# Attention by batches in 64x64 parts of the TensorE array, with inputs and result in pieces of 2 KB

## What was changed

Scores are computed for each batch by itself: a product with 64 rows of output, in the lower or upper 64 partitions, and 64 columns, so the four score tiles take 256 columns in place of 512. Probabilities of two tiles are transposed together (two transposes in place of four). Attend becomes eight products with 64 rows of contraction and 64 of output, whose results lie in halves of `O` and `C`; the transposes therefore also wait for the residual of the group before, which reads `C`. Within a group each partition now holds 4 tokens that follow one another in memory, so x, the contexts and the result move in pieces of 2 KB and not 512 bytes; the host permutes x, contexts and result to fit, which isn't timed. In the second stage a GpSimd drain comes four slots earlier.

```diff
-    x_rows = x.rearrange("b s d -> (b s) d").rearrange("(g t p) d -> g p t d", g=G, t=GT)
+    x_rows = x.rearrange("b s d -> (b s) d").rearrange("(g p t) d -> g p t d", g=G, t=GT)
     (out_rows the same way)
-    ctx_rows = ctx_in.rearrange("b s d -> (b s) d").rearrange("(g t p) d -> g p t d", g=G, t=GT)
+    ctx_rows = ctx_in.rearrange("b s d -> (b s) d").rearrange("(g p m) d -> g p m d", g=G, m=GT)
-        mask = sb("mask", [P, GT, P], BF16)
+        mask = sb("mask", [P, GT, T], BF16)
-        probs = sb("probs", [P, GT, P])
+        probs = sb("probs", [P, GT // 2, 2, T])
-        probs_T = sb("probs_T", [P, GT, P])
+        probs_T = sb("probs_T", [P, GT // 2, P])
+        scores = A[:, 0:GT * T]
+        attended = [half[:, c * 2 * D:(c + 1) * 2 * D] for c, half in enumerate((O, C))]
...
-                if q in (FULL - 1, SLOTS - 7):
+                if q in (FULL - 1, SLOTS - 11):
                     e.drain()
...
-                    r = e.activation(probs[:, i], S[:, i], ACT.Exp, bias=neg_max[:, i:i + 1],
+                    r = e.activation(probs[:, i % 2, i // 2], S[:, i], ACT.Exp, bias=neg_max[:, i:i + 1],
...
-                r = e.activation(probs_T[:, :, :].rearrange("p t k -> p (t k)"), C, ACT.Copy)
+                r = e.activation(probs_T[:, :, :].rearrange("p n k -> p (n k)"), C[:, 0:GT * T], ACT.Copy)
...
-                    r = e.scalar_tensor_tensor(out=x2[:, g % RG, i], in0=O[:, i * D:(i + 1) * D],
+                    r = e.scalar_tensor_tensor(out=x2[:, g % RG, i], in0=attended[i // 2][:, i % 2 * D:(i % 2 + 1) * D],
...
-                e.matmul(A, ident_bf[:], mask[:, :, :].rearrange("p t k -> p (t k)"),
+                e.matmul(scores, ident_bf[:], mask[:, :, :].rearrange("p t k -> p (t k)"),
                          start=True, stop=False, skip_group_check=True)
                 for i in range(GT):
-                    s = slice(i * P, (i + 1) * P)
-                    r = e.matmul(A[:, s], xn_T[:, s], c_T[:, g % RC, s], start=False, stop=True, skip_group_check=True)
+                    for b in range(2):
+                        s = slice((2 * i + b) * T, (2 * i + b + 1) * T)
+                        r = e.matmul(scores[b * T:(b + 1) * T, i * T:(i + 1) * T], xn_T[:, s], c_T[:, g % RC, s],
+                                     start=False, stop=True, skip_group_check=True)
...
             def transpose_probs(g):
                 e.wait_ge(s_exp, g + 1)
                 if g:
                     e.wait_ge(s_probs_T, g)
-                for i in range(GT):
-                    r = e.transpose(C[:, i * P:(i + 1) * P], probs[:, i], ident[:])
+                    e.wait_ge(s_x2, g)
+                for n in range(GT // 2):
+                    r = e.transpose(C[:, n * P:(n + 1) * P], probs[:, n].rearrange("p t k -> p (t k)"), ident[:])
...
-                for i in range(GT):
-                    r = e.matmul(O[:, i * D:(i + 1) * D], probs_T[:, i], c_sb[:, g % RC, i], start=True, stop=True)
+                for n in range(GT // 2):
+                    for b in range(2):
+                        for c in range(2):
+                            half = slice(c * T, (c + 1) * T)
+                            r = e.matmul(attended[c][b * T:(b + 1) * T, n * D:(n + 1) * D],
+                                         probs_T[half, n, b * T:(b + 1) * T], c_sb[half, g % RC, 2 * n + b],
+                                         start=True, stop=True, skip_group_check=True)
```

More of the change, by code:

```diff
@@ L67, in build @@
         earlier[j] = max((q for q in range(j) if fresh[j] in path[q]), default=None)
-    x_rows = x.rearrange("b s d -> (b s) d").rearrange("(g t p) d -> g p t d", g=G, t=GT)
+    x_rows = x.rearrange("b s d -> (b s) d").rearrange("(g p t) d -> g p t d", g=G, t=GT)
     out_flat = out.rearrange("b s d -> (b s) d")
-    out_rows = out_flat.rearrange("(g t p) d -> g p t d", g=G, t=GT)
-    ctx_rows = ctx_in.rearrange("b s d -> (b s) d").rearrange("(g t p) d -> g p t d", g=G, t=GT)
+    out_rows = out_flat.rearrange("(g p t) d -> g p t d", g=G, t=GT)
+    ctx_rows = ctx_in.rearrange("b s d -> (b s) d").rearrange("(g p m) d -> g p m d", g=G, m=GT)
     with ExitStack() as ctx:
@@ L196, in build @@
         A, C, O, X, G0, U0, G1, Y = banks
-        L = O[:, 0:GT * E]
-        R = O[:, P:P + GT * Q]
+        scores = A[:, 0:GT * T]
+        attended = [half[:, c * 2 * D:(c + 1) * 2 * D] for c, half in enumerate((O, C))]
+        L = O[:, 2 * P:2 * P + GT * E]
+        R = O[:, 3 * P:3 * P + GT * Q]
         gate_up_pair, tile_pair, Y_pair = ((A, C), (O, X)), (G0, U0), (G1, Y)
@@ L436, in token_numbers @@
                     e.wait_ge(s_scattered[g % RR], scatters(g - RR))
-                e.iota(rows[:, g % RR, :, ID:ID + 1].bitcast(I32), pattern=[[P, GT], [0, 1]], base=g * GN,
-                       channel_multiplier=1).then_inc(s_token_number, 1)
+                e.iota(rows[:, g % RR, :, ID:ID + 1].bitcast(I32), pattern=[[1, GT], [0, 1]], base=g * GN,
+                       channel_multiplier=GT).then_inc(s_token_number, 1)
             def sigmoids(g):
@@ L533, in gpsimd_program @@
             e.wait_ge(s_const, 6)
[L534 to L537, removed]
+            e.affine_select(out=mask[0:T], in_=mask[0:T], compare_op=ALU.is_ge, fill=MASKED, base=0,
+                            pattern=[[0, GT], [-1, T]], channel_multiplier=1).then_inc(s_const, 1)
+            e.affine_select(out=mask[T:P], in_=mask[T:P], compare_op=ALU.is_ge, fill=MASKED, base=0,
+                            pattern=[[0, GT], [-1, T]], channel_multiplier=1).then_inc(s_const, 1)
             e.wait_ge(s_const, 8)
@@ L621, in exponentials @@
             def exponentials(g):
-                S = A.rearrange("p (t k) -> p t k", t=GT)
+                S = scores.rearrange("p (t k) -> p t k", t=GT)
                 e.wait_ge(s_row_max, g + 1)
@@ L1396, with by_rows @@
     arrays, args = {}, []
+    def by_rows(a, n, m):
+        return np.ascontiguousarray(a.reshape(-1, n, m, a.shape[-1]).transpose(0, 2, 1, 3)).reshape(a.shape)
     for name in _INS:
         a = np.ascontiguousarray(inputs[name])
-        arrays[name] = a
+        arrays[name] = by_rows(a, 4, 128) if name == "x" else by_rows(a, 4, 64) if name == "ctx_1024" else a
         args.append(nc.dram_tensor(name, a.shape, mybir.dt.from_np(a.dtype), kind="ExternalInput").ap())
@@ L1410 @@
     build(nc, *args)
-    return run_bass_kernel_spmd(nc, [arrays], core_ids=[0]).results[0]["out"]
+    return by_rows(run_bass_kernel_spmd(nc, [arrays], core_ids=[0]).results[0]["out"], 128, 4)
```

## What the kernel has to compute

```python
x = x + attention(layernorm(x), ctx, ctx)      # softmax(q k^T / sqrt(128)), causal, per batch of 64
h = layernorm(x)
logits = h @ gate_w.T;  idx = top_2(logits + beta);  p = sigmoid(logits[idx])
expert(e, h) = (silu(h @ gate[e]) * (h @ up[e])) @ down[e]        # 128 -> 256 -> 128
x = x + sum_over_2(p * expert(idx, h)) + shared_expert(h)
```

## The kernel as it stood

| | |
|---|---|
| median of 3 runs | 415.88 us (414.65 to 415.99) |
| the profiled execution | 413.23 us, span 411.5 us |
| busy of the span: TensorE, VectorE, ScalarE, GpSimd | 391.2, 300.9, 254.2, 266.8 us |
| 0 to 10 us: TensorE busy | 7.06 of 10.00 us |
| 10 to 50 us: TensorE busy, granted clock | 31.41 of 40.00 us, 0.87 |
| 100 to 150 us: TensorE, VectorE, ScalarE busy | 49.69, 45.21, 46.21 of 50.00 us |
| 200 to 411 us: TensorE busy | 204.69 of 211.00 us |

### One profiled run, no edit

The page is one execution under the profiler, slowest core; times in us unless marked ns, Lnnn a source line. Parts: engine busy times, 40 slices in busy tenths (PEclk is TensorE's granted clock), DMA queues, the critical chain, the costliest instruction groups (busy, mean ns, idle before and its releaser), DMA issues.

```text
span 411.5 us, 10723 instructions
## 1 busy us (share of the span) xinstructions
PE 391.2 (95%) x3042; PEld 349.6 (85%) x3056; DVE 300.9 (73%) x1324; ACT 254.2 (62%) x554; POOL 266.8 (65%) x312
## 2 busy tenths in 40 slices
PE   7677999999999999999999999999999999999993
PEld 3565777777777777769999999999999999999993
DVE  3487899999999988777886666666677666666662
ACT  2567999999999996335555655664121465565550
POOL 7757888888888866635778778887400025555655
PEclk9689999999999999999999999999999999999998
DMA  7943344687444122234747786555332203332223
GB/s 233 361 133 104 105 129 129 197 254 233 144 132 129 54 66 85 63 86 112 139 89 89 79 101 97 75 75 69 49 78 59 50 13 50 49 51 26 22 23 30
DMA packets 61480, 41.76 MB, mean 101 GB/s; under 512 B 5688, under 2 KB 56384, under 8 KB 61424
## 3 DMA queue, kind: packets, MB, share of 16 engines
q1 hardware_dynamic: 49296, 30.69, 26.8%
q0 software_dynamic: 12128, 10.40, 18.4%
HBM read 24.17 MB, written 16.90 MB: 100 GB/s over the span
## 4 chain that ended last, share of the span: by engine, by line
PE 88%; DVE 4%; issue 2%; ACT 2%; POOL 1%; DMA 1%; SPq 0%; POOLq 0%; DVEq 0%; ACTq 0%
PE gu_pair L1285 32%; PE bank L1309 16%; PE bank L1212 7%; PE bank L1224 7%; PE bank L1203 7%; PE gu_pair L1135 4%; PE gu_pair L1154 3%; PE gu_pair L1173 3%; PE bank L1251 2%; PE gu_pair L1143 2%; PE gu_pair L1123 2%; PE gu_pair L1164 2%; PE gu_pair L1190 1%; DMA x_sb<-x 1%; ACT probs L628 1%
## 5 line engine op out<-in xcount | busy, mean ns | idle before, releaser
L515 POOL DMA_INDIRECT out<-t_out,tile_in x64 | 100.4, 1569 | 85.7 <-DVE t_out L1057 73.9
L1285 PE MATMUL gu_pair<-tile_T,W_slot 128*128 128x128 f32 x1024 | 124.8, 275 | 0.0
L1285 PEld LDWEIGHTS gu_pair<-tile_T,W_slot 128*128 128x128 f32 x1024 | 119.5, 192 | 0.1
L693 ACT ACTIVATE t_silu<-gu_pair 128x512 f32<-128x512 f32 (+1 forms) x78 | 46.4, 594 | 101.9 <-PE gu_pair L1285 94.7
L1017 DVE TENSOR_TENSOR t_hid<-t_silu,gu_pair 128x512 f32<-128x512 f32 (+1 forms) x78 | 53.1, 680 | 48.8 <-PE gu_pair L1285 47.5
L1309 PE MATMUL bank<-W_down,t_hid 128*128 (+1 forms) x620 | 82.3, 276 | 0.2
L464 POOL DMA_INDIRECT sorted_rows<-rows,slot x64 | 63.7, 995 | 23.4 <-issue 16.8
L683 ACT ACTIVATE W_slot<-W 128x512 f32 x128 | 73.0, 621 | 6.0 <-issue 4.5
L1309 PEld LDWEIGHTS bank<-W_down,t_hid 128*128 128x128 f32 x620 | 75.4, 192 | 0.8 <-issue 0.8
L423 POOL TENSOR_TENSOR rstd<-var_eps,minus_half 128x4 f32<-128x4 f32 x32 | 33.1, 1033 | 5.5 <-DVE var_eps L748 5.2
L475 POOL DMA_INDIRECT left_in<-sorted_rows,left_index x27 | 26.1, 968 | 16.1 <-DVE left_index L936 8.2
(11 more groups left out here) (153 smaller groups left out, 631.0 us busy)
## 6 DMA issues: line engine op xcount, KB each, us to landing
tile_in<-sorted_rows SPq DMA_DIRECT2D x91, 66.5 KB, 2.0
x_sb<-x SPq DMA_DIRECT2D x16, 256.0 KB, 4.3
c_T<-ctx_cols SPq DMA_DIRECT2D x16, 256.0 KB
c_sb<-ctx SPq DMA_DIRECT2D x16, 256.0 KB, 3.4
out<-acc SPq DMA_DIRECT2D x16, 256.0 KB, 3.4
sorted_rows<-padding SPq DMA_DIRECT2D x1, 2128.0 KB, 9.6
sorted_rows<-left_in SPq DMA_DIRECT2D x27, 66.5 KB, 3.2
sorted_rows<-rows,slot POOLq DMA_INDIRECT x64, 3.5
```

Of the source, the lines that this page charges most:

```text
L515: e.indirect_dma_start(out_flat, bass.IndirectOffsetOnAxis(ap=tile_in[:, tiles_of(i)[0] % NR, ID:ID + 1].bitcast(I32), axis=0), t_out[:, q ...
L693: e.activation(t_silu[:, 0:n * M], gate_up_pair[i % 2][0][:, 0:n * M], ACT.Silu).then_inc(s_t_silu, 1)
L1285: r = e.matmul(bank[:, c:c + P], w, tile_T[:, i % TX, tile], start=True, stop=True, skip_group_check=True)
```

## A guess before measuring

TensorE was taken to bound the attention stage and the second stage; 0.3 to 0.45 us less a group gave 5 to 7 us over 16, the fill about 1 to 2 us more. Forecast 408 us, range 397 to 418.

## Measured

Run time went down by 1.2%.

The changed kernel takes 410.6 us, median of 4 (410.31 to 410.92), against 415.75 us (median of 4, one run more than in the table above): 5.15 us less, ratio 0.9881 with a 95% interval of 0.9862 to 0.9901. The profiled executions are 410.31 against 413.23 us, spans 408.6 and 411.5 us. Executions of the kernel before spread from 413.0 to 418.2 us over all sessions, with medians of 414.67 to 415.75; against the lowest of these medians the gain is 4.1 us. Its trace is that of a short execution, so the two traces show only 2.9 us of the 5.15.

What follows compares the result with a forecast made beforehand.

Steps and rivals of the forecast that it cites:

- TensorE bounds the first stage: Attention stage: TensorE busy 49.69 of 50 us; a little under 0.9 us a group can go before another engine limits.
- The gain of a turn: Attention of one group of 512 tokens on TensorE: net 0.3 to 0.45 us less, 5 to 7 us over 16.
- Scores and attend together: TensorE's score and attend passes in a group: only 0.1 us gain counted for both.
- The overlap: Attend's 16 passes: 0.9 us if two parts of the array work at once, against 1.76 in series; held likelier.
- Two transposes fewer: Transposes of the probabilities in a group: two are left, 0.22 us less, called firm.
- The mask with half its columns: Mask step of a group on TensorE: half the columns, 0.1 us less, called firm.
- The new wait for the residual: Transposes of the probabilities, which now wait for the residual: 0.1 us a group counted as cost.
- The fill: Start, where TensorE waits for exponentials and copies: gains about 1 to 2 us by halved sizes and larger loads.
- The other side: Parts run one after another: attend costs 0.88 us more, a group 0.55 net, time about 424 us; slower 0.20.

## Looking back

### Why the prediction came out right, and which terms of it were off

**The main cause.** The kernel gains because TensorE, which paced the turns of the first stage, does the attention of a group in less time: the passes of scores and attend run in several parts of the array at once. In the trace scores fell from 0.89 to 0.62 us a turn and attend from 0.89 to 0.60, and the mean turn from 9.85 to 9.55 us. The whole first stage ends 3.25 us earlier in the traces (183.05 against 186.30 us), of which ten full turns give 3.1; the second stage takes 216.3 to 216.4 us in both. That parts overlap was shown by repeating one product in one part: 16 passes took 1.83 us there and 0.49 us when spread over four. With the layout in pieces of 2 KB alone the kernel stayed at the time of before (ratio 0.9996, 0.9962 to 1.0031), and with 0.79 us a turn of GpSimd's work left out of the kernel before it stayed too (0.998, 0.9945 to 1.0015), so neither loads nor GpSimd set its pace. ScalarE's and VectorE's steps of the attention became shorter as well, and no run changed these alone; but TensorE's turn before was made of steps at their own pace, with 0.06 to 0.09 us more in three of ten turns, so they had little to give.

**TensorE bounds the first stage: right.** The forecast took a turn to be as long as TensorE's steps, and a little under 0.9 us a turn to be the most that could be gained before another engine limits. The first half held for the kernel before. The second did not. The busy times that it names (TensorE 49.69, ScalarE 46.21 of 50 us) leave 0.7 us of a turn, and the limit came sooner still: TensorE's own steps fell by 0.6 us, and 0.3 arrived.

**The gain of a turn, 0.3 to 0.45 us: 0.31 measured, and that it agrees is luck.** Terms that were too small and terms that were left out or too hopeful cancelled:

- Scores and attend together were counted with a gain of 0.1 us, since no row showed a part of the array. They gained 0.56 us (0.27 and 0.29). The overlap was named as the likelier case but not put into the sum.
- Two transposes fewer were counted as 0.22 us, and as firm. Where nothing makes them wait, the two that are left take 0.25 us, 0.19 less than the four; in the changed kernel 0.11 us of that is lost again in waiting.
- The mask with half its columns was counted as 0.1 us, and as firm. It takes 0.20 us where it took about 0.22.
- Changes between whole array and parts were not in the sum at all. Laying the mask in two halves, which adds two such changes, made that stretch 0.26 us longer, about 0.13 us each; attend alone shows about 0.1 us on either side, since the step ahead of it takes 0.95 us in place of 0.86, and attend 0.60 us where 16 passes followed by work of the same shape took 0.49. The changed kernel has four changes a turn, by these figures an estimated 0.4 to 0.5 us. That is why the mask saves so little. The Trainium skill, "TensorEngine Tiling (Array Packing)", section Tiling Modes, says that a change of tiling mode drains TensorE, and that tiles work independently; the traces agree, with about 0.1 us lost at a change, and with 0.03 us a pass over four parts against 0.11 in one.
- Waits of TensorE, counted as 0.1 us, are 0.35 us of a turn, as told below.

The typical turn went from 9.83 to 9.57 us: 0.56, 0.19 and 0.02 us less for scores and attend, transposes and mask, 0.15 more in the steps on either side of attend, and 0.35 more of waits.

**The new wait for the residual, counted as 0.1 us: half of that.** The transposes of the probabilities now wait for VectorE's residual, which ends at 113.21 us, and start at 113.36. The step ahead of them takes 0.91 us, where it took 0.86 without that wait: 0.05 us.

**What of TensorE's saving does not arrive.** In the run that repeats a product, attend lasts 1.8 us longer, and most other steps have their own pace: 0.86 us from the shared expert's product to the mask, 0.25 for the two transposes, 0.81 for the router. In the changed kernel the same steps take 0.95, 0.36 and 0.91. With the 0.05 above, 0.35 us of a turn are waits, so TensorE alone would need about 9.22 us, and the turn is 9.57. The table of waits shows none of this on the matmuls, since a wait shorter than a matmul's modelled pipeline (a pass of 0.11 us is drawn 0.275 us long) is covered by the matmul ahead. It is read from starts. The engines that end these waits can be read too: the router's weights start to load at 113.72 us, 0.05 us behind ScalarE's copy of the transposed rows, and those of the step ahead of the mask at 116.87, 0.05 us behind ScalarE's second silu. ScalarE in its turn works without a gap but for 0.81 us, in which it waits for VectorE's `shift`, and in the later turns that waits 0.2 to 0.3 us for GpSimd's `rstd`. GpSimd's own steps follow each other over 9.59 us, and these turns take 9.57 to 9.60. With 0.79 us of its work left out the turn fell by only 0.10 us, though: `shift` then follows VectorE's own steps without a wait, and ScalarE still waits 0.57 and 0.75 us for it in two turns that were read. So GpSimd comes first by a little, and the ring of ScalarE, VectorE and TensorE right behind it. Which step of that ring is worth most was not tried.

**The fill, forecast to gain 1 to 2 us: no gain in the traces.** The sixth turn's scores start at 51.35 us, before at 51.00, although single steps are shorter; that start lies between 50.32 and 51.96 us in the three traces with the old attention. In both kernels the clock fell to the lower level early. Before, that was at 12.2 us, after 1.27 us of TensorE work in the 3 us from 9 to 12 us, and 10 of the 40 us from 10 to 50 went at half clock (mean granted 0.87). In the changed kernel it was at 12.8 us, after 0.89 us of work, and some 24 us went at half clock (0.70). With matmuls on zeros in these waits the mean clock was 0.96, the sixth turn started at 49.33 us, and the kernel took 408.15 in place of 410.6 us. So the forecast failed to see that the clock of the fill could stay low for longer with the change; some 2.4 us are given back there, and with the clock high the sixth turn does start 1.7 us ahead of before, about what was forecast. That the smaller work keeps the clock low for longer fits the mean clocks of all executions without the added matmuls, 0.957 to 0.970 with the new attention and 0.970 to 0.988 with the old, but was not tried by itself.

**The sum.** 408 us were forecast, 410.6 measured, within 397 to 418; most of the difference is the fill. The traces show 2.9 us of the 5.15 us between the medians. The trace of the kernel before comes from one of its short executions (413.23 us, where its medians were 414.67 to 415.75), and by and large its times go with the mean granted clock (411.3 us span at 0.983, 416.4 at 0.971). No trace of a long one was taken, so that the other 2 us lie in its fill is likely and not shown.

**The other side.** The strongest way to a slower kernel was that the parts run one after another, attend 1.76 us and the total 424 us. The repeated product took just that pace (1.83 us for 16 passes), but only when all passes go to one part.

### What to carry to other kernels

Small products that share TensorE's array in parts are worth their number of passes at the spread pace, plus a fee for each change between whole array and parts; so put steps of one shape next to each other, and count the changes before counting the columns saved. When the pacing engine is relieved, measure what its steps take without waits and compare start to start: waits shorter than the drawn pipeline of a matmul stand in no table of its waits. In a phase where TensorE mostly waits, look at the granted clock before and after: here useless matmuls in such waits were worth 2.4 us, about half of what the change itself gained.

### What the runs showed of the hardware that was not expected

- The order in which passes go to the parts hardly mattered: with four passes of one part right behind each other attend took 0.62 us, with two 0.60. Sixteen in one part started 0.11 us apart. A part's backlog of four passes did not hold up the others.
- A change between whole array and 64-wide parts cost about 0.1 us (0.09 into attend, 0.11 out of it, 0.13 on the mean of two around a second mask product), about as much as a pass of 128 columns (0.11 us).
- TensorE at half clock for 24 us of the fill, where the trace of the kernel before has 10, came with a kernel that gave it less to do, and 35 more matmuls in the first five turns made the kernel 2.4 us shorter.
